# The second routing, moved into the last MLP's stage

## The diff under test

A new stage, `perceptron_and_dispatch`, takes the place of the MLP stage and of the second routing. Its steps are quarters: t counts two chunks of the MLP, 4 quarters a batch, and 13 more follow the last batch. Pair p does its work at the offsets d = t - 8p - 8: statistics at -3 and 0, normalization at 2 and 3, turning at 4 and 5, the gate at 6, the choice of experts at 7 to 9, the rank at 10, the slots at 11 and 12. The gate and the rank write to the unused half of a bank of the MLP's output. The heads are read where they lie instead of through a copy. ScalarE computes each activation twice, once rounded, where VectorE made the rounded copy before. The weights of the two experts are computed for all tokens at the end. There are two buffers for a pair's rows where there were three, and no loop instruction.

```diff
--- before.py
+++ after.py
@@ -1375,6 +1375,447 @@
                 table.plan(dve, before, total_ready, gate_ps, ks, js, plan_step)
+def perceptron_and_dispatch(nc, sb, ps, sem, c, h, ao, B, packed, w_gate, b_gate, table):
+
+    L = "_p"
+    HC = 8
+    W = HC * 512
+    E = table.experts
+    K = 2
+    BATCHES = 2
+    T, N = NT * BATCHES, B // BATCHES
+    BUFS = 2
...
+    gate_ps, rank_ps = (y_ps[i][1][0:TT, 256:256 + T * E] for i in range(2))
...
+    QUARTERS = 4 * B + 13
+    STATS_AT, SPREAD_AT, NORMALIZE_AT, TURN_AT = {-3: 0, 0: 1}, 0, {2: 0, 3: 1}, {4: 0, 5: 1}
+    GATE_AT, ROWS_AT, ROUTE_AT, RANK_AT, SEND_AT = 6, {6: 0, 7: 1}, {7: 0, 8: 1, 9: 2}, 10, {11: 0, 12: 1}
+    mlp_turns = {HC // 2 - 2: (0, 1), HC // 2 - 1: (2,)}
+
+    def pairs(t):
+
+        return [(p, t - 8 * p - 8) for p in range(N)]
+
+    def half(k):
+        return range(NT * k, NT * k + NT)
...
+    def sent(p):
+
+        return scattered[p % BUFS], 16 * T * K * (p // BUFS + 1)
+
+    with nc.Block() as block:
...
+            def root(p):
+                pool.wait_ge(var_ready, p + 1)
+                pool.tensor_tensor(rstd[:], var_eps[:], minus_half[:], ALU.pow).then_inc(rstd_ready, 1)
+
+            def send(p, tiles):
+                pool.wait_ge(xs_ready, p + 1)
+                pool.wait_ge(slots_ready, p + 1)
+                for i in tiles:
+                    for k in range(K):
+                        pool.indirect_dma_start(table.x_rows,
+                                                bass.IndirectOffsetOnAxis(ap=slot[p % BUFS][k][:, i:i + 1], axis=0),
+                                                rows_of[k][p % BUFS][:, i, :], None).then_inc(scattered[p % BUFS], 16)
+
+            root(0)
+            root(1)
+            for p in range(N):
+                send(p, half(0))
+                if p + 2 < N:
+                    root(p + 2)
+                send(p, half(1))
+            for p in range(N - BUFS, N):
+                pool.wait_ge(*sent(p))
+
+        @block.tensor
+        def _(pe):
...
+            def down(n, m):
+                pe.wait_ge(g_low, HC * n + m + 1)
+                if m == 0 and n >= 2:
+                    pe.wait_ge(y_taken, 2 * n - 2)
+                    p, odd = (n - 4) // 2, n % 2
+                    if p >= 0:
+                        pe.wait_ge(rank_taken if odd else gate_taken, p + 1)
+                for i in range(NT):
+                    out = y_ps[n % 2][i // 2][0:TT, 256 * (i % 2):256 * (i % 2) + 256]
+                    t = slice(TT * i, TT * i + TT)
+                    for j, (x, w) in enumerate(((g_hi, w_hi), (g_lo, w_hi), (g_hi, w_lo))):
+                        got = pe.matmul(out, x[m % 4][:, t], w[:, m, 256:512], start=(m == 0 and j == 0 and i != 1),
+                                        stop=(m == HC - 1 and j == 2), skip_group_check=True)
+                got.then_inc(down_done, 1)
+
+            def gate(p):
+                pe.wait_ge(taken, T * (p + 1))
+                pe.wait_ge(y_taken, 2 * min(2 * p + 3, B))
+                for i in range(T):
+                    for a in range(2):
+                        got = pe.matmul(gate_ps[:, E * i:E * i + E], xt[:, a, TT * i:TT * i + TT], g_w[:, a, :],
+                                        start=(i == 0 and a == 0), stop=(a == 1), skip_group_check=True)
+                got.then_inc(gate_filled, 1)
...
+            for t in range(QUARTERS):
+                n, q = divmod(t, 4)
+                now = {d: p for p, d in pairs(t)}
+                rows = [(now[d], i) for d in TURN_AT if d in now for i in half(TURN_AT[d])]
+                if n < B:
+                    up(n, 2 * q)
+                    up(n, 2 * q + 1)
+                    if n + 1 < B:
+                        turn_heads(n + 1, mlp_turns.get(q, ()))
+                if rows:
+                    turn_row(*rows[0])
+                if t > 0 and t <= 4 * B:
+                    down(*divmod(2 * t - 2, HC))
+                if rows:
+                    turn_row(*rows[1])
+                if t > 0 and t <= 4 * B:
+                    down(*divmod(2 * t - 1, HC))
+                if rows:
+                    turn_row(*rows[2])
+                if GATE_AT in now:
+                    if now[GATE_AT] == 0:
+                        pe.wait_ge(loaded, 32)
+                        pe.wait_ge(made, MADE)
+                    gate(now[GATE_AT])
+                if RANK_AT in now:
+                    rank(now[RANK_AT])
...
+            def activate(n, m):
+                if HC * n + m >= 2:
+                    act.wait_ge(g_low, HC * n + m - 1)
+                act.wait_ge(up_filled, HC * n + m + 1)
+                act.activation(g_hi[m % 4][:, 0:SP1], up_ps[m % 2][:, 0:SP1], ACT.Silu)
+                act.activation(g[m % 2][:, 0:SP1], up_ps[m % 2][:, 0:SP1], ACT.Silu).then_inc(act_done, 1)
...
+            def address(p, part):
+
+                r = p % BUFS
+                act.wait_ge(xn_ready, T * p + NT * part + NT)
+                if part == 0:
+                    if p == 0:
+                        act.wait_ge(made, MADE)
+                    if p >= BUFS:
+                        act.wait_ge(*sent(p - BUFS))
+                    for k in range(K):
+                        act.copy(rows_of[k][r][:, :, 256], home[:, k, T * p:T * p + T])
+                for i in half(part):
+                    got = act.copy(xs[r][:, i, 0:256], xn[r][:, i, 0:256])
+                if part == 1:
+                    got.then_inc(xs_ready, 1)
...
+            for t in range(QUARTERS):
+                n, q = divmod(t, 4)
+                if n < B:
+                    activate(n, 2 * q)
+                    activate(n, 2 * q + 1)
+                    if n + 1 < B:
+                        high(n + 1, mlp_turns.get(q, ()))
+                for p, d in pairs(t):
+                    if d in TURN_AT:
+                        take(p, half(TURN_AT[d]))
+                    if d in ROWS_AT:
+                        address(p, ROWS_AT[d])
+            act.wait_ge(shift_ready, N)
+            act.activation(expo[:], shift[:], ACT.Exp).then_inc(exp_done, 1)
...
+            def cut(n, m):
+                dve.wait_ge(act_done, HC * n + m + 1)
+                dve.tensor_tensor(g_lo[m % 4][:], g[m % 2][:], g_hi[m % 4][:].bitcast(F32), ALU.subtract).then_inc(g_low, 1)
+
+            def take(n):
+                dve.wait_ge(down_done, HC * (n + 1))
+                for b, tiles in ((0, 2), (1, 1)):
+                    src = y_ps[n % 2][b][0:TT, 0:256 * tiles].rearrange("p (t d) -> p t d", d=256)
+                    rows = h[:, NT * n + 2 * b:NT * n + 2 * b + tiles, :]
+                    dve.tensor_tensor(rows, rows, src, ALU.add).then_inc(y_taken, 1)
+
+            def measure(p, part):
+                dve.wait_ge(y_taken, 2 * (2 * p + part + 1))
+                if p > 0 and part == 0:
+                    dve.wait_ge(aggr_done, T * p)
+                for i in half(part):
+                    dve.bn_stats(stats[:, i, :], h[:, T * p + i, :]).then_inc(stats_done, 1)
+
+            def spread(p):
+                if p > 0:
+                    dve.wait_ge(xn_ready, T * p)
+                for i in range(T):
+                    dve.wait_ge(stats_done, T * p + i + 1)
+                    dve.bn_aggr(mean_var[:, i, :], stats[:, i, :]).then_inc(aggr_done, 1)
+                dve.wait_ge(aggr_done, T * (p + 1))
+                dve.tensor_scalar(var_eps[:], mean_var[:, :, 1], EPS, None, ALU.add).then_inc(var_ready, 1)
+
+            def normalize(p, part):
+
+                dve.wait_ge(rstd_ready, p + 1)
+                if p >= BUFS and part == 0:
+                    dve.wait_ge(*sent(p - BUFS))
+                for i in half(part):
+                    dve.tensor_scalar(xn[p % BUFS][:, i, 0:256], h[:, T * p + i, :], mean_var[:, i, 0:1],
+                                      rstd[:, i:i + 1], ALU.subtract, ALU.mult).then_inc(xn_ready, 1)
...
+            def route(p, part):
+                if part == 0:
+                    if p == 0:
+                        dve.wait_ge(loaded, 32)
+                        dve.wait_ge(made, MADE)
+                    dve.wait_ge(gate_filled, p + 1)
+                    dve.tensor_tensor(logits[:], gate_ps.rearrange("p (t e) -> p t e", e=E),
+                                      bias[:].unsqueeze(1).to_broadcast([TT, T, E]), ALU.add).then_inc(gate_taken, 1)
+                    dve.wait_ge(gate_taken, p + 1)
+                    choose(logits, 0)
...
+            def send(p, k):
+
+                if k == 0:
+                    dve.wait_ge(rank_filled, p + 1)
+                    dve.wait_ge(hot_ready, p + 1)
+                    dve.tensor_copy(ranks[:], rank_ps.rearrange("p (t e) -> p t e", e=E)).then_inc(rank_taken, 1)
+                    then(dve.tensor_copy(before[:, 0, :], before[:, T, :]))
+                    dve.wait_ge(rank_taken, p + 1)
+                    if p >= BUFS:
```

(261 more changed lines are left out.)

## The program it belongs to

```python
# second attention, its end: out is what the heads give, [16, 333, 256]
h1 = out @ W1.T                      # 256 -> 1024
h1 = h1 * sigmoid(h1)
h = h + h1 @ W2.T                    # 1024 -> 256
# second experts: six of them, two for each token
x = layernorm(h)
gate_logits = einsum('bsd,de->bse', x, Wg) + bg
topk_w, topk_idx = top_k(gate_logits, 2)
topk_w = softmax(topk_w)
combine = sum(one_hot(topk_idx, 6) * topk_w[..., None], axis=-2)
y = gelu(einsum('bsd,edh->ebsh', x, W1e) + b1) @ W2e + b2
h = h + einsum('ebsd,bse->bsd', y, combine)
```

## Baseline

| | us |
|---|---|
| time, median of 3 runs | 2938.1 (2935.22 to 2939.86) |
| the profiled execution's own time | 2936.82 |
| its span in the trace | 2935.1 |
| MLP: first and last start of its activation (L1701) | 2074.9, 2333.1 |
| routing: first and last start of a scatter (L1107) | 2364.3, 2530.2 |

### One profiled run, no edit

One profiled execution on the slowest core, in us unless ns is written; L12 is line 12 of the kernel. 1 busy time (PEld: TensorE's weight loads), 2 busy tenths in 40 slices (PEclk: granted clock), 3 DMA queues, 4 the chain that ended last, 5 costly groups with the idle time before them and its releaser, 6 DMA issues. The chain is left out here.

```text
span 2935.1 us, 60064 instructions
## 1 busy us (share of the span) xinstructions
PE 2357.3 (80%) x18764; PEld 2075.1 (71%) x18764; DVE 1687.2 (57%) x4823; ACT 1430.3 (49%) x3333; POOL 635.6 (22%) x593
## 2 busy tenths in 40 slices
PE   7849999999979489985888888887799844299990
PEld 6737777777757389974776767665799843299990
DVE  6645555555538545655555565563455555377875
ACT  4427766777644234433555555554222221277770
POOL 0000000000004533422112112210100068444451
PEclk9958999999988689996898898888899955699995
DMA  5410000000002333311211211111100022377767
GB/s 168 117 69 2 1 1 1 1 1 1 1 5 61 98 124 102 103 61 47 63 57 59 63 56 59 59 60 48 57 19 23 6 49 67 116 217 214 221 191 237
DMA packets 158658, 213.35 MB, mean 73 GB/s; under 512 B 53863, under 2 KB 131451, under 8 KB 152700
## 3 DMA queue, kind: packets, MB, share of 16 engines
q1 hardware_dynamic: 64558, 136.33, 14.8%
q0 software_dynamic: 53856, 35.43, 5.1%
q10 hardware_dynamic: 40174, 40.72, 4.4%
HBM read 118.92 MB, written 86.11 MB: 70 GB/s over the span
## 5 line engine op out<-in xcount | busy, mean ns | idle before, releaser
L927 DVE TENSOR_REDUCE neg_max_a<-work_a 111x2 f32<-111x444 f32 (+2 forms) x896 | 415.6, 520 | 203.7 <-PE work_a L611 202.1
L787 ACT ACTIVATE probs_a<-score_t_a 111x446 f32<-111x446 f32 (+2 forms) x768 | 359.5, 524 | 97.7 <-PE score_t_a L646 93.3
L646 PE MATMUL score_t_a<-q_t_a,k_t_a 128*111 128x112 f32 (+3 forms) x1536 | 342.3, 340 | 0.0
L643 PE MATMUL score_t_a<-mask_t_a,ident_bf 111*128 111x224 bf16 (+3 forms) x1024 | 268.0, 306 | 78.3 <-DMA q_t_a<-max_rows_a 63.8
L611 PE MATMUL work_a<-k_t_a,q_t_a 128*111 128x444 f32 (+2 forms) x896 | 328.3, 440 | 0.0
L646 PEld LDWEIGHTS score_t_a<-q_t_a,k_t_a 128*111 128x111 f32 x1536 | 272.2, 216 | 7.3
L283 POOL TENSOR_TENSOR ln_rstd_a<-ln_var_eps_a,ln_minus_half_a 111x3 f32<-111x3 f32 x32 | 27.8, 869 | 1070.0 <-DVE ln_var_eps_a L272 1070.0
L606 PE MATMUL work_a<-mask_s_a,ident_bf 111*128 111x444 bf16 (+3 forms) x896 | 254.6, 296 | 1.4
L1661 PE MATMUL y_ps_e<-w_hi_e,g_hi_e 128*111 128x256 f32 x828 | 239.0, 289 | 0.0
L1661 PE MATMUL y_ps_e<-w_lo_e,g_hi_e 128*111 128x256 f32 x828 | 232.3, 281 | 0.0
L1661 PE MATMUL y_ps_e<-w_hi_e,g_lo_e 128*111 128x256 f32 x828 | 232.3, 281 | 0.0
(11 more groups left out here) (263 smaller groups left out, 6242.1 us busy)
## 6 DMA issues: line engine op xcount, KB each, us to landing
raw_e<-in_e_w_dram SPq DMA_DIRECT2D x37, 1026.0 KB
top_x_rows<-switch_zeros ACTq DMA_DIRECT2D x16, 2117.2 KB
img<-in_x_dram SPq DMA_DIRECT2D x48, 384.0 KB, 3.4
raw_e<-in_f_w_dram SPq DMA_DIRECT2D x8, 2052.0 KB
x_now_e<-top_x_rows SPq DMA_DIRECT2D x37, 289.1 KB
y_c<-top_y_rows SPq DMA_DIRECT2D x32, 288.0 KB
q_t_a<-max_rows_a SPq DMA_DIRECT2D x512, 2.6 KB
switch_x_rows<-switch_zeros SPq DMA_DIRECT2D x1, 5328.0 KB
```

Of the source, the lines that this page charges most:

```text
L643: pe.matmul(out, c.ident_bf[:, :], mask_t[:, 0:n].unsqueeze(1).to_broadcast([TT, out.shape[1], n]), start=(at_part == 0), stop=False, skip ...
L646: got = pe.matmul(bank[0:TT, at:at + NQ[j]], k_t[:, key(u, w), TT * j:TT * j + TT], q_t[:, u, TT * j:TT * j + NQ[j]], start=False, stop=(a ...
L787: act.activation(probs[p % 3][:, k, 0:n], score_bank(p, k)[0:TT, 0:n], ACT.Exp, scale=SCALE)\
L927: dve.tensor_reduce(neg_max[g][:, i, at_pair, which[0]:which[0] + w], src[0:TT, 0:w * NK[i]].rearrange("p (h k) -> p h k", h=w), AX.X, ALU ...
```

## Expected

TensorE was taken to bound the last MLP, GpSimd's scatters to set the routing's end. 32 + 48 + 70 = 150 us instead of 201, 51 less, perhaps 1 or 2 more from the heads: 2886 us, range 2858 to 2916.

## Timing with the edit

Faster: a run takes 1.6% less time than it did.

The kernel after the change takes 2891.56 us (median of 4 runs, 2888.02 to 2894.38), the kernel before 2937.27 us in the same comparison: ratio 0.9843, 95% interval 0.9826 to 0.986. It is 45.7 us faster; some 52 less was forecast (2886 us).

A forecast was written before the change was run, and what follows sets the result against it.

The forecast's parts named there:

- Behind the MLP some 70 us stay of 201: After the MLP: a 19 us wait, 5 to pair 6's slots, 24 scatters (39.6), 6.4 to the next stage.
- The moved products cost TensorE 32 us in the MLP: Inside the MLP: gate products about 18.5 us at full clock, turns 11 to 14, ranks a few; some 32 before its end.
- GpSimd's order and two buffers stall TensorE, for five pairs in the MLP: In the MLP: pair p's second half-send follows pair p+2's variance, delaying VectorE's normalization and stalling TensorE five times.
- These stalls take some 8 us each, and 1 or 2 more by the clock, 45 to 50 together: In the MLP: normalization delayed 19 us, VectorE 3 more, TensorE needing it after about 14; five stalls, 45 to 50 us.
- the forecast of the MLP's increase and the tail together: MLP and the stretch behind it: 32 + 48 + 70 = 150 us instead of 201, so 51 less.
- Reading the heads in place saves 1 or 2 us: Reading the heads where they lie may save 1 or 2 us more, beyond the 51 us.
- The clock may stay at half through half of the MLP: Strongest way to slower: stalls hold TensorE at half clock, 145 us more, about 3031 us; chance of slower 0.04.
- ScalarE and VectorE have room: In the MLP: ScalarE's second activation and VectorE's added steps fit in those engines' spare time; no size given.

## Afterwards

### Why the prediction was right, and where a term was too small

The cause of the gain, outright: the routing of pairs of batches had run behind the MLP for 200.8 us, with TensorE at half clock and GpSimd scattering rows at one DMA per 1.65 us. Inside the MLP it costs 30.7 us of TensorE's time, and 58.6 us remain behind, as long as GpSimd's order doesn't get in the way. That is 111.5 us less, and with only that order put right the kernel took 2828.03 us, 111.0 less than the 2939.07 of the kernel before. The change as it stands took 2891.6: 57.9 us are given back in the MLP and 11.7 behind it. Half a pair's scatters stand behind the root (the power taken of the variances) of the pair after next, which waits for its variance, and that pair's rows need the buffer that those scatters read. The Trainium skill says in TensorE: Matmul & The Clock Gate, section "Architectural detail: the array is 16× 32×32, not 1× 128×128", that each of GpSimd's cores works strictly first in, first out; the trace agrees, as ready scatters stood behind a root for 12.6 us.

Point by point, each step of the forecast in a few words and then what was measured:

- Behind the MLP some 70 us stay of 201: right, 70.3 of 200.8 measured. The chain in it was as forecast too: a wait for the third-last pair's scatters, then 24 scatters in a row, then 6.2 us to the next stage.
- The moved products cost TensorE 32 us in the MLP: 30.7 measured, without the waits (293.0, the MLP with GpSimd's order changed, less 262.3). That it came so close is partly luck: the clock's drops behind the gate's products, described below, are 5.1 of it and stood in no term, so the work itself is 25.6, some 6 less than forecast.
- GpSimd's order and two buffers stall TensorE, for five pairs in the MLP: right, 5 waits. Both halves of the reason are shown: with the scatters sent ahead of the root the MLP took 293.0 us, with a third buffer and the order kept 294.7, against 350.9; the whole kernels took 2828.0 and 2830.3 us, against 2891.6.
- These stalls take some 8 us each, and 1 or 2 more by the clock, 45 to 50 together: this is the term that missed. The waits alone were 47.2 us, 9.4 each, and the MLP lost 57.9 with them, so 10.7 more, 2.1 a time. These are the clock: behind the five waits TensorE worked at half clock for 3 to 6 us each time, and its busy time there, times the missing share of the clock, adds up to 10.5 us. In the wait from 2243.2 to 2252.9 of the kernel after, the way from the batch's end to the normalization took 20.2 us, not 19 (2230.41, when VectorE took the batch's output, to 2250.65): a step of the routing of another pair stood before the statistics, and the root took 1.96 us, not 1.36. VectorE's work behind it took 2.2 us, not 3, and TensorE reached its wait after 12.8 us, not 14. The waits and their clock were put 10 us too small (48 for 57.9), which is more than the whole difference between 150 us, the forecast of the MLP's increase and the tail together, and the 158.9 measured; the moved products were 1.3 less than forecast.
- Reading the heads in place saves 1 or 2 us: the first activation came 3.7 us sooner, 0.5 of which had been gained before the stage. From the last ScalarE instruction of the attention to the first activation it was 27.9 us instead of 31.1, and it was 2.9 to 3.3 us less in the kernels with GpSimd's order changed, with a third buffer and with one activation, which start alike. ScalarE's wait for the first weights is 2.2 of that (20.1 us instead of 22.3), so at most some 1 us is left for the heads; no run takes them alone.
- The clock may stay at half through half of the MLP: it didn't. The mean granted clock was 0.91. It was down to 0.50 around each of the five waits and, for some 3 us each, behind three of the seven bursts of the gate's small products. The Trainium skill says in TensorE: Matmul & The Clock Gate, section "HAM oscillation — how this bites in real kernels", that a wait in which TensorE idles can bring its clock down, so that the next burst starts cold; the trace agrees, with 1.00 before the wait of 9.7 us and 0.50 at its end.
- ScalarE and VectorE have room: right. With ScalarE's second activation taken back, VectorE had 44.7 us more work and the MLP was 6.5 us longer; the time of that kernel, 2902.9 us, can't be told from that of the change within its interval.

One thing was not foreseen and stays open: the stages behind were 3.1 us longer in the profile after (400.2 for 397.1), and 4 to 6 in those of the three kernels of the experiments. The traces show where part of it lies: in the next experts' stage TensorE waits again for loads of rows after the first one, 1.8 us in two waits with the change and 2.6 to 3.5 us in three to six waits in the others, where the kernel before has no such wait. Why the loads come later is not shown.

### What to carry to other kernels

An engine's queue is one line: before work is interleaved, go through each queue and ask of every wait what stands behind it and who needs that. Here a 2 us operation that waits for something late, put in the middle of work that was ready, cost some 60 us (2891.6 against 2828.0); behind the ready work it waits 0.4 to 2.7 us. When a stage moves into another, the number of buffers it had alone (three here) should be checked again with the times of the new places; and a stretch of memory whose content is dead, as the unsplit weights, can be the missing buffer.

### What the runs showed of the hardware

TensorE's clock fell where its record shows no pause. Behind the 24 small products of a gate (6 columns each, 2.4 us in a row) the clock dropped in three of the seven cases inside the MLP, both with the change and with GpSimd's order changed; it was four with the third buffer and five with one activation on ScalarE. In the MLP before, without the gate's products, the clock is 1.00 throughout. In the kernel with GpSimd's order changed one such burst began at 2203.99 and one, without a drop, at 2242.26; stretches of 2 us of that kernel:

```profile
2204.00:2206.00 2.00, 2.00 (x24) 2.00 (x22) 0.00 (x0) 0.10 (x1) 1.66 (x2) 1.00 0.27 62
2206.00:2208.00 2.00, 2.00 (x13) 2.00 (x13) 0.00 (x0) 0.00 (x0) 1.43 (x2) 0.68 0.27 52
2208.00:2210.00 2.00, 2.00 (x10) 1.95 (x10) 0.51 (x1) 1.11 (x3) 1.69 (x2) 0.50 0.34 91
...
2242.00:2244.00 2.00, 2.00 (x23) 2.00 (x21) 0.00 (x0) 0.41 (x2) 1.70 (x2) 1.00 0.32 59
2244.00:2246.00 2.00, 2.00 (x17) 2.00 (x18) 0.00 (x0) 0.21 (x1) 1.60 (x2) 1.00 0.26 65
```

TensorE shows as busy throughout (2.00 of 2.00), and yet the clock went from 1.00 to 0.50. The ends of products are modelled in this record, so short gaps between them are not ruled out. Each drop costs about 1.7 us (0.32 x 2 + 0.50 x 2, and the end of it), 5 us for three; with the change they are 5.1 of the 15.6 us that the low clock cost in the MLP, and the waits the other 10.5. That the small products bring it about is read from their place, and not tested; why four of seven had no drop is open.

The root, a power of 111x6 values on GpSimd, took 1.89 to 1.96 us in seven of eight cases and 1.36 in the eighth, behind the MLP, where VectorE did little beside it; in the kernel before, the roots of both layers took 1.32 to 1.37. That VectorE's work lengthens it is not tested. The scatters kept their pitch of 1.65 us inside the MLP and out of it, and 4.2 to 4.7 us from issue to landing.
